# A two-layer attention and recurrence kernel: v goes to its copies by way of DRAM, under a new order list

## The chip, the core and the metric

One core of a Trainium2 chip runs the whole kernel in one launch. The metric is the device time of one execution in microseconds. The engines are TensorE (PE), VectorE (DVE), ScalarE (ACT), GpSimd (POOL) and SyncE (SP, which here only issues DMAs).

## The reference, cut to what matters

64 sequences of 64 tokens and 256 features go through two layers. The first is a cross attention with a feed-forward block (`context` and `x` are the inputs); the second is a recurrent layer with a decay, 32 heads of 8 channels, and a second feed-forward block. The change touches the recurrence of the second layer:

```python
k = (xk @ Wk.T).reshape(B, L, H, S)
v = (xv @ Wv.T).reshape(B, L, H, S)
def step(s, inp):
    k_l, v_l, w_l, r_l = inp
    a = k_l[..., :, None] * v_l[..., None, :]
    out = jnp.einsum('bhs,bhst->bht', r_l, faaaa * a + s)
    s_new = a + w_l[..., None] * s
    return (s_new, out)
```

Each head keeps an 8 x 8 state, so every value of v is multiplied by 8 values of k: v has to stand in 8 places.

## The kernel before

All arrays lie feature-major: 128 partitions, two chunks of features, and the 512 tokens of a group along the free dimension. A group is 8 sequences (`GB`), there are 8 groups (`NG`), numbered 0 to 7 below as in `kv0:7`, the step kv0 of group 7. The attention layer of group g + 1 runs beside the recurrent layer of group g.

**One order list for all engines.** `RUN` (line 138) is a written-out list of steps with their groups, made by a planner. `walk` (line 416) goes through it once for each engine and emits that engine's steps, so each engine runs its own steps in the order in which they stand in the list and waits on semaphores for the others. `WARM` (line 108) gives numbers of filler matmuls, steps `warm0` to `warm9`, that TensorE runs in the last group and whose results nobody reads. Which PSUM bank a step writes, and where ScalarE loads an activation table, follow from the list.

**The recurrence of a group.** TensorE's rk, rv, rr and rg make k, v, r and the gate from mixed inputs (the mixing is `mv0_scale` and its like on VectorE, `mv_add` and its like on GpSimd, with `mg_scale` and `mg_add` for the gate). ScalarE copies k, v and r from PSUM to SBUF (`rk_out`, `rv_out`, `rr_out`; `rv_out` is the function `v1_out`, line 951, which writes `v_sb`). Then eight parts n = 0 to 7 follow:

- `spread` n (line 478, SyncE): two DMAs of 256 KB each copy 16 rows of v to 128 partitions, each row 8 times, from `v_sb` into `vb`. `vb` has two buffers (`NV`), so spread n waits until the kv product n - 2 has read its buffer.
- `kv` n (line 1381, GpSimd, its instruction at line 1392): the product k v into `st`, which has three buffers (`NST`); kv n waits until a fold on TensorE has read part n - 3.
- `seed` n, `scan` n, `read` n on VectorE: the start state, the scan along the tokens (line 1266) and the product with r (line 1277).
- `wkv` m on TensorE (line 734) folds parts 2m and 2m + 1 into PSUM. `add_y0` and `add_y1` on VectorE add it to the bonus term, which comes from `r_u_k` (GpSimd), `bonus` (TensorE) and `bonus_v` (VectorE).

Then come a group norm (`gn_sq`, `ysq_sum`, `gvar`, `gn_rstd`, `gn_norm`), the gate (`gate_g`, `gate`), the output projection `wo`, a layer norm (`ln2_...`, with `ln2_shift`, line 1312) and the second feed-forward (`fr`, `fk`, `fv`, `x3`). `store` (line 493) writes a group's result to DRAM; `ln2_shift` of the next group waits for it.

The wait of `v1_out` on the spreads before (lines 952 and 953) keeps v in place until all eight spreads of the group before have read it.

Of the kernel before, what the change touches and what calls it, by code (L numbers as in the profile page):

```python
# [10 lines left out]
P = 128  # L11
B, T, D = 64, 64, 256
DC = D // P
# [4 lines left out]
N = GB * T  # L18
# [7 lines left out]
HH = RH // DC  # L26
# [33 lines left out]
for _n, _w in C_PARTS:  # L60
# [17 lines left out]
    bonus_full=1, folded=4, gvar_full=1, wo_full=2, mean2_full=1, var2_full=1, fr_full=2, fk_full=2, fv_full=2,  # L78
# [29 lines left out]
WARM = [7, 5, 13, 4, 5, 6, 2, 5, 11, 3]  # L108
# [25 lines left out]
for _i in range(len(WARM)):  # L134
# [166 lines left out]
def bass_attention_rwkv_kernel(nc, tokens, xres_in, mask_in, state_in, weights, vectors, consts, out):  # L301
    with ExitStack() as ctx:  # L302
# [57 lines left out]
        sx2 = sb("sx2", [P, DC, N])  # L360
        xr2 = sb("xr2", [P, DC, N])
        cent2, frt, kk = y, sq_t, xr2


        banks = [ctx.enter_context(nc.psum_tensor(f"bank{i}", [P, N], F32)) for i in range(8)]
        s = {n: ctx.enter_context(nc.semaphore(n)) for n in [*PER, *ONCE]}
# [1103 lines left out]
```

## Time and profile before

| what | us |
|---|---|
| median of 3 runs | 1092.33 (1091.7 to 1094.49) |
| profiled execution, its own time | 1092.3 |
| its span, first to last instruction | 1090.5 |
| TensorE busy | 982.3 |
| VectorE busy | 792.5 |
| ScalarE busy | 582.6 |
| GpSimd busy | 424.1 |

Busy time is a sum over instructions; register, branch, semaphore and DMA-issuing instructions don't count. All filler matmuls count as busy TensorE time. A wait for several semaphores is put down to the one that came last. Where an answer of the timeline merges several instructions into one row, the row gives the start of the first and the time to the end of the last.

### The profile page before, as it was taken

To read this page: it belongs to the slowest core of one execution; us is meant where nothing else is said; L and a number is where in the kernel's file an instruction comes from. 1 tells how busy PE (TensorE), PEld (TensorE's weight loads), DVE (VectorE), ACT (ScalarE), POOL (GpSimd) and SP (SyncE) were. 2 spreads that over 40 slices of the span, in tenths; PEclk is the share of its full clock that TensorE was granted. 3 is DMA by queue.
4 is the path that set the end of the run, shared out by engine and by line. 5 is a ranking of instruction groups with operands and counts; after the bars stand their busy time and mean duration, and the time that the engine had idled before them with its cause. 6 is when DMAs were issued, how large, how long until landed. Compare 5 with 4: busy or idle time off the path is not lost. (4 is left out here: it accounts for less than half of the span.)

```text
span 1090.5 us, 14862 instructions
## 1 busy us (share of the span) xinstructions
PE 982.3 (90%) x5198; PEld 497.1 (46%) x5198; DVE 792.5 (73%) x1071; ACT 582.6 (53%) x1649; POOL 424.1 (39%) x292
## 2 busy tenths in 40 slices
PE   8699799979999899989998799978999799977776
PEld 5445444444434453454444454444544454323443
DVE  1432549877897778876778878768888778978962
ACT  5745854386426864286534973376732893144112
POOL 0410472227341472326432374225530385226400
PEclk9899899989999999989999999989999999988898
DMA  7100236202751053322443044600551035307400
GB/s 301 55 1 1 87 40 85 32 2 29 120 97 49 1 74 46 58 69 36 63 56 85 9 62 52 131 2 1 71 95 32 2 50 67 62 0 97 58 20 20
DMA packets 28330, 60.40 MB, mean 55 GB/s; under 512 B 2944, under 2 KB 4064, under 8 KB 28000
## 3 DMA queue, kind: packets, MB, share of 16 engines
q1 hardware_dynamic: 28256, 59.45, 31.5%
q8 instruction: 42, 0.69, 0.3%
q14 instruction: 32, 0.26, 0.1%
HBM read 21.69 MB, written 4.19 MB: 24 GB/s over the span
## 5 line engine op out<-in xcount | busy, mean ns | idle before, releaser
L1392 POOL TENSOR_TENSOR st<-vb,k_sb 128x1008 f32<-128x1008 f32 x64 | 164.0, 2572 | 262.5 <-PE bank L743 181.9
L1360 POOL TENSOR_TENSOR work<-work,precip 128x512 f32<-128x512 f32 x128 | 133.0, 1065 | 292.9 <-DVE precip L1100 292.8
L850 ACT ACTIVATE work<-bank,nmax 128x128 f32<-128x128 f32 x512 | 179.5, 411 | 84.8 <-DVE nmax L1091 50.1
L1266 DVE TENSOR_TENSOR_SCAN st<-wsh,st 128x512 f32<-128x512 f32 x128 | 190.5, 1530 | 4.6 <-POOL st L1392 3.6
L850 ACT ACTIVATION_READ_ACCUMULATOR work<-bank,nmax 128x1 f32 x512 | 128.5, 251 | 0.0
L1370 POOL TENSOR_TENSOR ring<-ring,xa 128x512 f32<-128x512 f32 x80 | 99.8, 1275 | 50.2 <-DVE ring L1202 46.8
L505 PE MATMUL bank<-ring,wt 128*128 128x512 f32 x256 | 116.2, 599 | 0.4 <-DVE ring L1202 0.4
L505 PE MATMUL bank<-kT,wt 128*128 128x512 f32 x256 | 113.9, 596 | 1.1 <-DVE v_tok L1082 1.1
L632 PE MATMUL bank<-work,wt 128*128 128x512 f32 x256 | 112.8, 595 | 0.0
L1091 DVE TENSOR_REDUCE nmax<-bank 128x4 f32<-128x512 f32 x128 | 79.3, 681 | 29.1 <-PE bank L567 29.0
L1277 DVE TENSOR_TENSOR st<-st,r_sb 128x1024 f32<-128x1024 f32 x64 | 93.3, 1469 | 0.6
L579 PE MATMUL bank<-con,work 128*128 128x128 f32 x512 | 74.3, 291 | 17.2 <-POOL work L1360 7.4
L505 PE MATMUL bank<-h,wt 128*128 128x512 f32 x192 | 87.1, 598 | 2.7 <-DVE y L1227 1.6
L885 ACT ACTIVATE work<-bank,cols 128x512 f32<-128x512 f32 x64 | 43.0, 691 | 82.0 <-PE bank L505 81.9
L861 ACT ACTIVATE work<-bank 128x512 f32<-128x512 f32 x128 | 68.3, 611 | 23.9 <-PE bank L579 23.6
L579 PEld LDWEIGHTS bank<-con,work 128*128 128x128 f32 x512 | 59.0, 148 | 41.5 <-POOL work L1360 27.8
L505 PEld LDWEIGHTS bank<-kT,wt 128*128 128x128 f32 x256 | 47.9, 190 | 64.3 <-issue 57.9
L632 PEld LDWEIGHTS bank<-work,wt 128*128 128x128 f32 x256 | 48.1, 190 | 62.1 <-issue 61.4
L505 PEld LDWEIGHTS bank<-ring,wt 128*128 128x128 f32 x256 | 46.7, 190 | 57.0 <-issue 53.2
L505 PE MATMUL bank<-xr,wt 128*128 128x512 f32 x128 | 61.4, 624 | 2.8 <-DVE xr L1322 2.3
L817 ACT ACT_TABLE_LOAD x48 | 61.6, 1283 | 0.9
L1100 DVE RECIPROCAL precip<-psums 128x4 f32<-128x4 f32 x128 | 18.2, 167 | 56.0 <-ACT work L850 55.6
(132 smaller groups left out, 1473.1 us busy)
## 6 DMA issues: line engine op xcount, KB each, us to landing
vb<-v_sb SPq DMA_DIRECT2D x128, 256.0 KB, 6.2
h<-in_tokens SPq DMA_DIRECT2D x8, 1024.0 KB, 5.8
x<-in_xres SPq DMA_DIRECT2D x8, 512.0 KB, 7.5
result<-xr SPq DMA_DIRECT2D x8, 512.0 KB, 7.3
wt<-in_weights SPq DMA_DIRECT2D x1, 2656.0 KB, 20.5
mask_i<-in_mask SPq DMA_DIRECT2D x8, 256.0 KB, 6.3
wt<-in_weights SPq DMA_DIRECT2D x1, 2048.0 KB, 13.6
wt<-in_weights SPq DMA_DIRECT2D x2, 512.0 KB, 5.0
```

The source lines that it names most:

```text
L505: mm = nc.tensor.matmul(out_tile, weight[:, kc, c * P:(c + 1) * P], moving(kc), start=(kc == 0), stop=(kc == chunks - 1))
L579: mm = nc.tensor.transpose(tile(f"probT{ch}{r}", g)[:, i * P:(i + 1) * P], prob[:, r, i, :], const("ident"))
L632: mm = nc.tensor.matmul(tile(f"mlp{c}", g)[:, :], w("mlp2", HC)[:, kc, c * P:(c + 1) * P], hid[:, kc, :], start=(kc == 0), stop=(kc == HC ...
L817: nc.scalar.preload_act_table_set(LOADS[g, step])
L850: e = nc.scalar.activation(prob[:, r, i, :], tile(f"score{ch}{r}", g)[:, i * KEYS:(i + 1) * KEYS], ACT.Exp, bias=nmax[:, ch % 2, r, i:i + ...
L861: nc.scalar.activation(probT[:, r, :, :].rearrange("p i q -> p (i q)"), tile(f"probT{ch}{r}", g)[:, :], ACT.Copy).then_inc(s["probT_ready" ...
L1091: nc.vector.tensor_reduce(nmax[:, ch % 2, r, :], tile(f"score{ch}{r}", g)[:, :].rearrange("p (i k) -> p i k", k=KEYS), AX.X, ALU.max, nega ...
L1266: scan = nc.vector.tensor_tensor_scan(part(g, n)[:, j, :], wsh[:, c, :, :].rearrange("p b t -> p (b t)"), part(g, n)[:, j, :], 0.0, ALU.mu ...
L1277: nc.vector.tensor_tensor(part(g, n), part(g, n), both(r_sb[:, c, :]), ALU.mult).then_inc(s["rs_ready"], 1)
L1360: nc.gpsimd.tensor_tensor(prob[:, r, :, :], prob[:, r, :, :], precip[:, ch % 2, r, :].unsqueeze(2).broadcast_to([P, CB * DC, KEYS]), ALU.m ...
L1370: nc.gpsimd.tensor_tensor(y, y, xa[:, c, :, 1:T + 1], ALU.add).then_inc(s[f"mixed_{m}"], 1)
L1392: nc.gpsimd.tensor_tensor(part(g, n).rearrange("p j (b t) -> p j b t", b=GB)[:, :, :, 1:T], spread[:, :, :, 0:T - 1], k_of, ALU.mult).then ...
```

## The change

v is stored once per group, in two DMAs of 256 KB by the new step `keep_v`, to a scratch tensor `v_rows` in DRAM (two buffers), and the sixteen spread DMAs of a group read it from there. `v1_out` of the next group waits for these two stores instead of for the spreads; a spread waits for both stores instead of for the half of v that it needs.

```diff
-    bonus_full=1, folded=4, ...
+    v_kept=32, bonus_full=1, folded=4, ...
-WARM = [7, 5, 13, 4, 5, 6, 2, 5, 11, 3]
+WARM = [1, 9, 9, 3, 5, 5, 5, 2, 4, 9, 2]
...
+        v_rows = nc.dram_tensor("v_rows", (2, P, DC, N), F32).ap()
...
+            def keep_v(g):
+                hold(sp, "v_spread0", at("v_spread0", g - 2, 128))
+                hold(sp, "v_spread1", at("v_spread1", g - 2, 128))
+                for c in range(DC):
+                    hold(sp, "v1_ready", at("v1_ready", g, c + 1))
+                    sp.dma_start(v_rows[g % 2, :, c, :], v_sb[:, c, :]).then_inc(s["v_kept"], 16)
+
             def spread(n):
                 c, jc, j0 = PARTS[n]
                 buf = n % NV

                 def step(g):
-                    sp.wait_ge(s["v1_ready"], at("v1_ready", g, jc + 1))
+                    hold(sp, "v_kept", at("v_kept", g, 32))
                     hold(sp, "kv_ready", at("kv_ready", g, n - NV + 1))
                     for j in range(2):
                         row = RH * (j0 + j) + HH * c
-                        src = v_sb[row:row + HH, jc, :]
+                        src = v_rows[g % 2, row:row + HH, jc, :]
...
-            walk({"load_keys": keys, "load_resid": resid, "next_state": next_state, "store": store,
+            walk({"keep_v": keep_v, "load_keys": keys, "load_resid": resid, "next_state": next_state, "store": store,
...
             def v1_out(g):
-                hold(act, "v_spread0", at("v_spread0", g - 1, 128))
-                hold(act, "v_spread1", at("v_spread1", g - 1, 128))
+                hold(act, "v_kept", at("v_kept", g - 1, 32))
                 hold(act, "bv_ready", at("bv_ready", g - 1, 1))
```

The list `RUN` is made anew. It has the same steps, and `keep_v` and one filler step more. On TensorE some sixty steps stand one or a few places from where they stood, on the other engines it is alike; fillers are now 54 matmuls instead of 61. In the last groups the engines' own orders read (cut to where they differ most):

```
TensorE before  mixg:7 rv:7 ln2_var:6 dec:7 rk:7 rr:7 decay:7 warm0 fk:6 fr:6 wkv0:7 bonus:7 rg:7 warm1 wkv1:7 warm2 wkv2:7 fv:6 warm3 wkv3:7
TensorE after   warm0 rv:7 ln2_var:6 mixg:7 dec:7 rk:7 decay:7 rg:7 rr:7 warm1 wkv0:7 bonus:7 warm2 wkv1:7 fr:6 fk:6 warm3 wkv2:7 fv:6 warm4 wkv3:7
ScalarE before  rv_out:7 ln2_rstd:6 rk_out:7 ln2_out:6 dec_tanh:7 rr_out:7 decay_exp:7 fr_tanh:6 fk_sq:6
ScalarE after   rv_out:7 ln2_rstd:6 ln2_out:6 rk_out:7 dec_tanh:7 decay_exp:7 rr_out:7 fk_sq:6 fr_tanh:6
VectorE before  mg_scale:7 ln2_norm:6 seed2:7 ln2_shift:6 scan0:7 scan1:7 read0:7 read1:7 scan2:7 seed3:7 read2:7 scan3:7 ... gate_g:7 read6:7 scan7:7 read7:7 x3:6 add_y1:7 ysq_sum:7 gn_norm:7
VectorE after   ln2_norm:6 mg_scale:7 ln2_shift:6 scan0:7 scan1:7 read0:7 read1:7 scan2:7 seed3:7 bonus_v:7 seed4:7 scan3:7 ... read6:7 scan7:7 read7:7 x3:6 add_y1:7 ysq_sum:7 gate_g:7 gn_norm:7
GpSimd before   mg_add:7 kv0:7 r_u_k:7 kv1:7 kv2:7 kv3:7
GpSimd after    mg_add:7 kv0:7 kv1:7 kv2:7 r_u_k:7 kv3:7
SyncE after     load_resid:4 keep_v:4 store:2 spread0:4 ... load_resid:5 keep_v:5 store:3 spread0:5 ... keep_v:7 spread0:7
```

## Rows read from the trace of the kernel before

**Rows 1.** The page, busy time: engine, us, share of the span, instructions.

```profile
PE 982.3 (90%) x5198; PEld 497.1 (46%) x5198; DVE 792.5 (73%) x1071; ACT 582.6 (53%) x1649; POOL 424.1 (39%) x292
```

**Rows 2.** Windows: length, busy us per engine, granted clock, DMA share, GB/s.

```profile
345.00:465.00 120.00, 111.06 (x605) 54.04 (x603) 92.48 (x127) 69.13 (x193) 53.43 (x36) 0.99 0.33 52
...
950.00:1001.20 51.20, 38.21 (x123) 15.94 (x121) 40.56 (x48) 22.72 (x33) 23.76 (x15) 0.92 0.29 35
1001.20:1045.80 44.60, 36.63 (x121) 18.75 (x122) 42.64 (x38) 4.40 (x8) 14.35 (x5) 0.87 0.42 54
```

**Rows 3.** Waits by engine: who waits for whom, us in total, times, longest.

```profile
PE bank L593 <- ACT work L861: 8.1, 9, 1.1
...
DVE st L1266 <- POOL st L1392: 3.6, 1, 3.6
...
ACT v_sb L957 <- PE bank L505: 5.2, 5, 1.7
...
POOL st L1392 <- DMA vb<-v_sb: 78.2, 19, 13.7
```

**Rows 4.** DMA issues of three short windows: transfer, count, KB each, us to landing.

```profile
vb<-v_sb SPq DMA_DIRECT2D x2, 256.0 KB, 5.4
...
x<-in_xres SPq DMA_DIRECT2D x1, 512.0 KB, 4.4
...
result<-xr SPq DMA_DIRECT2D x1, 512.0 KB, 3.1
```

**Rows 5.** Timeline of ScalarE: start, us, line, operation, shape, count, idle before.

```profile
981.89 0.60 ACT L957 ACTIVATE v_sb<-bank 128x512 f32<-128x512 f32 x1 [1.04 <-PE bank L505]
...
984.52 0.63 ACT L997 ACTIVATE rstd_t<-rstd_t 128x512 f32<-128x512 f32 x1
...
987.99 1.51 ACT L1006 ACTIVATE xa<-y,cols 128x512 f32<-128x512 f32 x2
```

**Rows 6.** Timeline of VectorE, 983 to 1071 us.

```profile
983.77 1.66 DVE L1212 SCALAR_TENSOR_TENSOR ring<-bank,cols,sx 128x256 f32<-128x256 f32 x4 [1.31 <-PE bank L696]
985.35 1.35 DVE L1310 TENSOR_TENSOR y<-y,rstd_t 128x1024 f32<-128x1024 f32 x1
...
989.53 2.79 DVE L1317 TENSOR_TENSOR sx<-xa 128x512 f32<-128x512 f32 x2 [1.75 <-ACT xa L1006]
...
995.75 5.41 DVE L1326 SCALAR_TENSOR_TENSOR sx<-sx,cols,xa 128x512 f32<-128x512 f32 x2
...
1007.82 2.33 DVE L1266 TENSOR_TENSOR_SCAN st<-wsh,st 128x512 f32<-128x512 f32 x2
1012.04 0.18 DVE L1254 COPY st<-state 128x16 f32<-128x16 f32 x1 [1.90 <-PE bank L743]
...
1036.89 1.27 DVE L1220 SCALAR_TENSOR_TENSOR g_sb<-g_sb,bank 128x512 f32<-128x512 f32 x2
...
1045.12 0.68 DVE L1233 TENSOR_TENSOR y<-bank,y 128x512 f32<-128x512 f32 x1
...
1050.29 1.41 DVE L1285 SCALAR_TENSOR_TENSOR y<-y,cols,rstd_t 128x512 f32<-128x512 f32 x2 [2.66 <-ACT rstd_t L984]
...
1070.73 1.41 DVE L1326 SCALAR_TENSOR_TENSOR sx<-sx,cols,xa 128x512 f32<-128x512 f32 x2
```

**Rows 7.** Timeline of GpSimd, 979 to 996 us.

```profile
979.42 9.46 POOL L1370 TENSOR_TENSOR ring<-ring,xa 128x512 f32<-128x512 f32 x7 [0.18 <-DVE ring L1202]
988.84 2.33 POOL L1392 TENSOR_TENSOR st<-vb,k_sb 128x1008 f32<-128x1008 f32 x1
991.85 3.31 POOL L1378 TENSOR_TENSOR ring<-r_sb,k_sb 128x512 f32<-128x512 f32 x2 [0.68 <-ACT r_sb L964]
```

**Rows 8.** Timeline of TensorE, 1001 to 1014 us.

```profile
1001.22 6.26 PE L505 MATMUL bank<-sx,wt 128*128 128x512 f32 x8 [5.62 <-DVE sx L1326]
...
1010.84 1.06 PE L743 MATMUL bank<-st,con 128*32 128x512 f32 x8
1011.83 1.98 PE L730 MATMUL bank<-ring,con 128*128 128x512 f32 x4
```

More of the change, by code:

```diff
@@ L77 @@
     mean1_full=1, var1_full=1, t_full=2, m_full=8, mg_full=2, dec_full=1, w_full=2, rk_full=2, rv_full=2, rr_full=2, rg_full=2,
-    bonus_full=1, folded=4, gvar_full=1, wo_full=2, mean2_full=1, var2_full=1, fr_full=2, fk_full=2, fv_full=2,
+    v_kept=32, bonus_full=1, folded=4, gvar_full=1, wo_full=2, mean2_full=1, var2_full=1, fr_full=2, fk_full=2, fv_full=2,
     mask_ready=1, rsum_ready=1, x1sum_ready=1, sq1sum_ready=1, ysum_ready=1, x2sum_ready=1, sq2sum_ready=1, qx_ready=2, kT_ready=4, v_ready=4, max_ready=16, sum_ready=16, recip_ready=16, prob_ready=16,
```

239 rows, old and new, of tables (DRAINER, RUN) are left out of this document.

## Prediction

> **What bounds the kernel now.** I read the page first: TensorE is busy 90% of the span [rows 1]. Then the windows, because a mean over the run hides where the limit changes. In a middle group TensorE works 111 of 120 us and VectorE only 92; from 950 us on no next group feeds TensorE: in 950 to 1001 it works 38 of 51 us, and from 1001.2 to 1045.8 VectorE works 42.6 of 44.6 us while TensorE's share includes filler matmuls [rows 2]. So there are two regimes: a body whose length is TensorE's work plus waits at hand-offs, and a tail, the last group's recurrence, set by VectorE. The waits by engine come third, to see what v's spreading costs today. GpSimd's kv products wait 78.2 us for spread DMAs, in 19 places, but VectorE waits for a kv product once, 3.6 us, and ScalarE's write of v waits for TensorE alone (5.2 us), never for the spreads [rows 3]. The spread is slow and almost nobody who matters waits for it. Last the DMA view: a pair of 256 KB spreads with nothing beside it lands 5.4 us after issue, as a median of the two; a 512 KB load from DRAM took 4.4 us and a 512 KB store to DRAM 3.1 us [rows 4].
>
> The profiled execution took 1092.3 us for a span of 1090.5; the median of the runs shown is 1092.33, so a change of the span is added to 1092.3 as it is.
>
> **The DMAs, in the tail.** Added per group: two stores of 256 KB, and one more DMA wait before the first spread. v's second half is written at 982.5 [rows 5]. The two stores together move what the 3.1 us store moved, so they have landed by 985.6 at the latest; the lower bound is half of that. Spread 0 (512 KB in two DMAs) from DRAM takes 4.4 us if it behaves as the x load (990.0), or at least 5.4 if the rate belongs to the destination rather than to the source (991.0 and more). I take 4.4, the row with the same 2 KB pieces and the same direction. kv0:7 began at 988.84 [rows 7]; after the change it can begin at 990.0 to 991, and its 2.33 us end at 992.3 to 993.4. Its reader scan0:7 stands behind ln2_shift:6 on VectorE, which ended at 995.75 + 5.41 = 1001.16 [rows 6]. The work that hides this delay is ln2_shift:6; without that cover the tail would be 1.2 us longer. In the body scans wait for kv only in the one 3.6 us case, so shorter spreads give nothing there directly: I cost the DMAs at zero, with -3.6 and +1.2 as bounds.
>
> The SyncE queue: keep_v:g waits for v1_ready:g, and everything behind it waits too. What is new behind it and not a spread is store:2 and store:3, which now follow keep_v:4 and keep_v:5. VectorE's ln2_shift of the next group needs that store; it stands after the write of v in its group, and a 3.1 us store is short against the 11.6 us that ln2_shift:6 took from 989.53 to 1001.16 [rows 4, 6]. Cost zero; if the store were late VectorE would stop for up to about 3 us, once or twice. ScalarE's changed wait removes nothing, since the old one never bound [rows 3].
>
> **The new order, in the tail.** This is where the time moves.
> - gate_g:7 leaves the saturated stretch: 1.27 us at 1036.89. It now stands behind ysq_sum:7, where VectorE waits 2.66 us for ScalarE's rstd before gn_norm:7 [rows 6]. -1.27; zero if its tanh came late, but that is done long before.
> - fr:6 and fk:6 no longer stand ahead of wkv0:7. Now fk begins at 1001.22, wkv0 gets TensorE at 1010.84, and VectorE idles 1.90 us at 1012.04 because seed3 needs wkv0 [rows 6, 8]. read1 ends where scan2 begins, at 1007.8, and could release it at once. That wait goes. Next in line is bonus_v:7, moved up to stand behind seed3: it needs wkv0 (1.06) and bonus (1.98), 3.04 us after read1 [rows 8], while scan2 and seed3 fill 2.33 and 0.18 [rows 6]. 0.53 is left: -1.90 + 0.53 = -1.37.
> - bonus also needs r_u_k:7, which now stands behind kv2:7, and rr:7, now behind rg:7. kv2's spread waits for kv0: 992.3 + 4.4 = 996.7, kv2 to 999.0, r_u_k 3.31 more [rows 7], so 1002.3; it is needed about 1008.6 (read1 near 1007.5 plus wkv0). Cover 6 us, and 4 if spreads still take 5.4 or more.
> - ln2_shift:6 starts earlier. ScalarE's ln2_out:6 now stands ahead of rk_out:7. The rstd is ready at 984.52 + 0.63 = 985.15 [rows 5]; ln2_norm (1.35) to 986.5, ln2_out (1.51) to 988.0, and mg_scale (1.66) fits beside it to 988.16. So ln2_shift starts near 988.2 and not at 989.53 [rows 5, 6]: -1.3.
> - Against it: mg_scale later pushes the last piece of mg_add:7, some 1.35 us of GpSimd (9.46 us for seven pieces), into ln2_shift [rows 7]. VectorE pays for GpSimd beside it: the last pair of ln2_shift took 5.41 us there and 1.41 in the last group without GpSimd; the three pairs, about 4.2 us free, took 11.6 [rows 6]. So 0.64 us are lost per GpSimd microsecond: +0.9. The kv and r_u_k work is the same in sum; moving it inside VectorE's busy stretch I take as zero.
>
> Sum: -1.27 - 1.37 - 1.3 + 0.9 = -3.0, so 1092.3 - 3.0 = 1089.3. By bounds: about -5 if the exchange of GpSimd's work falls well, about 0 if the two moves on TensorE and ScalarE give nothing.
>
> The Trainium skill, "SBUF — State Buffer", section "Who interferes with whom", says that a VectorE instruction with two SBUF inputs and a GpSimd instruction that reads SBUF hold a shared port exclusively, and the later one fully blocks. By that rule the +0.9 is +1.35 and the sum -2.6, 1089.7; the trace agrees in direction, with 0.64 us lost per microsecond instead of 1.
>
> The rest of the chain, from ysq_sum:7 to the last store, keeps its instructions; fr_tanh:7 and fk_sq:7 change places, and the last fv still comes last. Filler matmuls fall from 61 to 54 and stand where TensorE has nothing else. ScalarE's table loads, counted from both order lists, stay 48.
>
> **The new order, in the body.** Some sixty TensorE steps move by one or two places. There TensorE's own work is unchanged, so only hand-offs can change; a typical one costs 0.9 us (8.1 us in 9 waits for ScalarE's copies) [rows 3]. The trace cannot say which way; zero, with one hand-off more or less per group as bounds: 8 x 0.9 = 7.2.
>
> **Rivals.**
> 1. TensorE becomes last in the tail. fr:6 and fk:6 now stand between wkv1:7 and wkv2:7. At the slow price of 6.26 us for eight matmuls [rows 8] these two and fv take 18.8; with wkv1 and wkv3 (1.06 each), ScalarE's square and the filler before wkv3 I estimate 24 us after read3. VectorE's work until add_y1:7 needs wkv3 is some 22 us by estimate: four scans at 2.33, four reads at half a scan each, x3 and small steps of 4, and three kv products beside them, 3 x 2.33 x 0.64. It costs about 2: 1091.3. For it: fk:6 took 6.26 after a wait, and the granted clock of that stretch was 0.87, a mixture of its two levels, 1.2 and 2.4 GHz [rows 2]. Against it: the pair now follows fillers and wkv1 directly. Chance 0.18.
> 2. The change doesn't do what it says: spreads from DRAM are as slow as from SBUF. Then kv0 and kv1 come 1 to 3 us later, behind the cover computed above, and VectorE may wait about 1 us for kv0: 1090.3. Chance 0.06.
> 3. Body hand-offs removed: one fewer per group, 1089.3 - 7.2 = 1082.1, or half of it. For it: TensorE has such waits in every group. Chance 0.18.
> 4. Slower: body hand-offs added. A TensorE step set one place earlier, ahead of an operand that is not ready, stops all behind it. One more per group is 1089.3 + 7.2 = 1096.5. It decides once more than seven such waits are added, since 1095.6 is the bound of a measurable loss. For it: GpSimd, ScalarE and VectorE all release TensorE within a microsecond in the attention steps [rows 3]. Chance 0.18.
> The forecast has the remaining 0.40.
>
> **How the numbers follow.** 0.3% (about 3.3 us) is what a measurement of this kernel can tell from no change; faster means below 1089.05, slower above 1095.6. The forecast lies on the edge: of its 0.40 some 0.22 fall below it; with rival 3 (0.18) and a few hundredths of the others faster has 0.44. Slower is rival 4 with a tail of nothing else: 0.18. Same: 0.38. The range takes in rivals 1, 2 and most of 3 and 4: 1082.5 to 1096.5.
>
> **What would show it.** After: VectorE's stretch from ln2_shift:6 to add_y1:7 about 3 us shorter than before (989.53 to 1045.80, 56.3 us [rows 6]); no wait of about 1.9 us before seed3:7; gate_g:7 in the gap before gn_norm:7; spreads landing within about 3 to 4.5 us of issue; GpSimd's wait for DMA far below 78 us; VectorE's wait for kv no longer than before. If VectorE idles for kv0:7, or TensorE's wkv3:7 comes after x3:6, the tail is wrong; if the tail is shorter and the time is not, the body took it.

## The result and the profile after

The changed kernel takes 1098.36 us as a median of 6 runs (1096.98 to 1104.02), beside 1091.35 us (6 runs) for the kernel before. The recorded ratio is 1.0077, 95% interval 1.0057 to 1.0096 (the two medians alone give 1.0064). It is slower, where "faster" had the largest chance and 1089.3 us was forecast, and it lies 1.9 us above the range. The profiled execution took 1098.2 us for a span of 1096.4, against 1092.3 and 1090.5 before: 5.9 us of span to find. In the medians and ratios of this document three executions are left out that were far slower than all others of their kernel (1186.95 us in e6, 2489.0 in e10, and 1293.13 in the kernel before beside e5 to e8).

The page after: busy time as in [rows 1], and the DMA queue (packets, MB, share of 16 engines' span).

```profile
PE 981.1 (89%) x5184; PEld 495.2 (45%) x5184; DVE 799.7 (73%) x1071; ACT 583.4 (53%) x1649; POOL 424.7 (39%) x292
...
q1 hardware_dynamic: 30560, 63.64, 17.8%
```

The waits after, which answer to [rows 3].

```profile
POOL st L1401 <- DMA vb<-v_rows: 40.6, 12, 6.4
...
DVE st L1275 <- POOL st L1401: 12.2, 6, 4.2
...
PE bank L515 <- DVE attn L1121: 8.3, 3, 5.1
PE bank L515 <- DVE xr L1331: 8.2, 3, 4.0
```

The DMA issues of the whole span after: transfer, count, KB each, median us to landing.

```profile
vb<-v_rows SPq DMA_DIRECT2D x128, 256.0 KB, 3.6
...
v_rows<-v_sb SPq DMA_DIRECT2D x16, 256.0 KB, 2.0
```

The transfers do what the change says. A spread lands in 3.6 us, where the whole span before has 6.2, and GpSimd's wait for them falls from 78.2 to 40.6 us. Yet VectorE is busy 7.2 us longer with the same instructions, waits 12.2 us for kv products instead of 3.6, and TensorE waits 8.3 us in three places for `attn` (2.5 us in one place before) and 8.2 us in three for the second pair of `ln2_shift` (2.3 us in one before). The longest is 5.1 us, for the step `pv3_out`, which writes `attn`.

**Where the time went.** The last addition of a group's attention layer, `x1_1` (line 1165 before, 1174 after), cuts the span into a head (up to `x1_1:0`), a body of seven periods and a tail. Windows over the body, first of the kernel before, then after; columns as in [rows 2].

```profile
102.34:954.99 852.65, 790.91 (x4314) 394.16 (x4308) 669.42 (x897) 488.82 (x1416) 369.26 (x252) 0.98 0.33 53
```

```profile
98.11:962.38 864.27, 792.88 (x4314) 395.37 (x4308) 674.97 (x900) 489.78 (x1416) 371.38 (x252) 0.97 0.17 55
```

The head is 4.2 us shorter (102.3 to 98.1), the body 11.6 longer (852.7 to 864.3), the tail 1.4 shorter: -4.2 + 11.6 - 1.4 = 6.0, the 5.9 of the span but for rounding. The head is no gain of the change: the runs below that share the new list end it anywhere from 97.9 to 103.3 us. In the body TensorE works only 2.0 us more, so 9.6 of the 11.6 us are idle TensorE. One period has most of it: `x1_1:4` to `x1_1:5` grows from 130.8 to 140.5, 9.7 us; the six others together grow by 1.9.

In that period, VectorE before, around `ln2_shift:3` (columns as in [rows 6]):

```profile
644.67 3.43 DVE L1317 TENSOR_TENSOR sx<-xa 128x512 f32<-128x512 f32 x2 [1.63 <-ACT xa L1006]
648.14 1.41 DVE L1322 SCALAR_TENSOR_TENSOR xr<-sx,cols,xa 128x512 f32<-128x512 f32 x2
649.59 1.42 DVE L1326 SCALAR_TENSOR_TENSOR sx<-sx,cols,xa 128x512 f32<-128x512 f32 x2
650.91 0.48 DVE L1110 TENSOR_SCALAR attn<-bank,con 128x256 f32<-128x256 f32 x1
```

and GpSimd before:

```profile
645.21 2.35 POOL L1392 TENSOR_TENSOR st<-vb,k_sb 128x1008 f32<-128x1008 f32 x1 [1.12 <-ACT k_sb L949]
650.74 2.46 POOL L1392 TENSOR_TENSOR st<-vb,k_sb 128x1008 f32<-128x1008 f32 x1 [3.18 <-DMA vb<-v_sb]
654.87 2.65 POOL L1392 TENSOR_TENSOR st<-vb,k_sb 128x1008 f32<-128x1008 f32 x1 [1.68 <-DMA vb<-v_sb]
```

and TensorE before, where fr:3, v0:6 and then `out:5` follow without a pause:

```profile
650.10 3.70 PE L505 MATMUL bank<-xr,wt 128*128 128x512 f32 x8
653.64 3.62 PE L544 MATMUL bank<-wt,h 128*128 128x256 f32 x16
657.09 3.60 PE L505 MATMUL bank<-attn,wt 128*128 128x512 f32 x8
```

The same steps after, VectorE:

```profile
646.72 3.44 DVE L1326 TENSOR_TENSOR sx<-xa 128x512 f32<-128x512 f32 x2 [1.59 <-ACT xa L1015]
650.19 4.39 DVE L1331 SCALAR_TENSOR_TENSOR xr<-sx,cols,xa 128x512 f32<-128x512 f32 x2
654.62 4.36 DVE L1335 SCALAR_TENSOR_TENSOR sx<-sx,cols,xa 128x512 f32<-128x512 f32 x2
...
659.41 0.48 DVE L1121 SCALAR_TENSOR_TENSOR attn<-bank,con,attn 128x256 f32<-128x256 f32 x1
```

GpSimd after:

```profile
647.24 5.11 POOL L1401 TENSOR_TENSOR st<-vb,k_sb 128x1008 f32<-128x1008 f32 x2 [1.07 <-ACT k_sb L959]
652.31 3.40 POOL L1387 TENSOR_TENSOR ring<-r_sb,k_sb 128x512 f32<-128x512 f32 x2
655.67 2.77 POOL L1401 TENSOR_TENSOR st<-vb,k_sb 128x1008 f32<-128x1008 f32 x1
```

and TensorE after, from rg:4 to `out:5`:

```profile
651.14 3.70 PE L515 MATMUL bank<-ring,wt 128*128 128x512 f32 x8
659.95 6.15 PE L515 MATMUL bank<-attn,wt 128*128 128x512 f32 x8 [5.10 <-DVE attn L1121]
```

Before, GpSimd stood still for 3.18 us while its next spread arrived, and in that gap VectorE ran the last two pairs of `ln2_shift` in 1.4 us each. After, kv0, kv1, r_u_k and kv2 of group 4 run from 647.2 to 658.4 without a pause, and the same pairs take 4.4 us each: `ln2_shift:3` takes 12.3 us instead of 6.3. `pv3_out:5` stands behind it on VectorE, and `out:5` on TensorE waits for that: 5.10 us of idle TensorE, and then eight matmuls in 6.15 us instead of 3.60, at a lower clock. The granted clock (third number from the end in the windows after) is 0.82 in the 5.11 us in which TensorE had no work, 0.60 in `out:5`, nearer to the lower of its two levels (1.2 and 2.4 GHz), and 1.00 behind it.

```profile
654.84:659.95 5.11, 0.01 (x2) 0.01 (x1) 5.08 (x5) 0.60 (x1) 3.59 (x2) 0.82 0.14 45
659.95:666.10 6.15, 6.15 (x9) 2.70 (x10) 4.13 (x5) 0.00 (x0) 0.00 (x0) 0.60 0.23 85
666.10:672.10 6.00, 6.00 (x15) 2.65 (x15) 5.96 (x7) 1.66 (x2) 0.00 (x0) 1.00 0.00 0
```

That is 5.1 + 2.55 = 7.65 of the 9.7 us. So the wait for the spreads, which looked like pure idling, had kept GpSimd off instructions of VectorE for which TensorE waits.

### The profile page after: what moved, and what is told of

It is laid out like the page before. It is cut to its first block and busy times, and to the rows that moved or that the text cites. A ratio compares the mean times of both kernels' runs of the same rounds, so it can differ in the third digit from the quotient of the medians.

```text
span 1096.4 us, 14801 instructions
## 1 busy us (share of the span) xinstructions
PE 981.1 (89%) x5184; PEld 495.2 (45%) x5184; DVE 799.7 (73%) x1071; ACT 583.4 (53%) x1649; POOL 424.7 (39%) x292
## 3 DMA queue, kind: packets, MB, share of 16 engines
q1 hardware_dynamic: 30560, 63.64, 17.8%
## 5 line engine op out<-in xcount | busy, mean ns | idle before, releaser
L1275 DVE TENSOR_TENSOR_SCAN st<-wsh,st 128x512 f32<-128x512 f32 x128 | 187.5, 1508 | 14.9 <-POOL st L1401 12.2
L515 PE MATMUL bank<-kT,wt 128*128 128x512 f32 x256 | 113.8, 596 | 0.0
L1286 DVE TENSOR_TENSOR st<-st,r_sb 128x1024 f32<-128x1024 f32 x64 | 87.8, 1382 | 0.5
L871 ACT ACTIVATE work<-bank 128x512 f32<-128x512 f32 x128 | 68.0, 613 | 17.8 <-PE bank L589 17.7
L515 PE MATMUL bank<-xr,wt 128*128 128x512 f32 x128 | 64.1, 648 | 9.0 <-DVE xr L1331 8.2
```

What stands on the lines that cost most here:

```text
L515: mm = nc.tensor.matmul(out_tile, weight[:, kc, c * P:(c + 1) * P], moving(kc), start=(kc == 0), stop=(kc == chunks - 1))
L871: nc.scalar.activation(probT[:, r, :, :].rearrange("p i q -> p (i q)"), tile(f"probT{ch}{r}", g)[:, :], ACT.Copy).then_inc(s["probT_ready" ...
L1275: scan = nc.vector.tensor_tensor_scan(part(g, n)[:, j, :], wsh[:, c, :, :].rearrange("p b t -> p (b t)"), part(g, n)[:, j, :], 0.0, ALU.mu ...
L1286: nc.vector.tensor_tensor(part(g, n), part(g, n), both(r_sb[:, c, :]), ALU.mult).then_inc(s["rs_ready"], 1)
```

## The experiments

My theory A was that GpSimd's products now collide with `ln2_shift`, and that the faster spreads cause it (the pauses are gone). The first rival, B, was that the new order list alone costs the time; C, later, that the protection of `ln2_shift` alone brings a gain, whatever the path of v. Ratios are to the kernel before, measured on the same chip in the same session.

| run | path of v | list | GpSimd waits for ln2_shift | median us | ratio, 95% interval |
|---|---|---|---|---|---|
| before | SBUF | old | no | 1090.34 to 1091.35 by session | 1 |
| after | DRAM | new | no | 1098.36 | 1.0077 (1.0057 to 1.0096) |
| e1 | DRAM | old | no | 1096.09 | 1.0047 (1.0028 to 1.0066) |
| e2 | SBUF | new | no | 1092.57 | 1.0016 (0.9995 to 1.0037) |
| e3 | DRAM | new | kv0 waits | 1081.48 | 0.9915 (0.990 to 0.993) |
| e4 | DRAM | old | kv0 waits | 1093.05 | 1.0026 (1.0013 to 1.0039) |
| e5 | SBUF | old | kv0 waits | 1097.66 | 1.0062 (1.0039 to 1.0086) |
| e6 | DRAM | old, mg_add ahead | kv0 waits | 1089.79 | 0.9996 (0.9982 to 1.001) |
| e7 | SBUF | new | kv0 waits | 1098.75 | 1.0072 (1.0049 to 1.0094) |
| e8 | DRAM | new | kv0:4 only | 1092.58 | 0.9997 (0.997 to 1.0025) |
| e9 | DRAM | new | kv1 waits | 1079.06 | 0.989 (0.9854 to 0.9925) |
| e10 | DRAM | new | kv0 waits for half | 1079.05 | 0.9893 (0.9859 to 0.9927) |
| e11 | DRAM | new, v0:6 moved | no | 1099.45 | 1.0082 (1.0066 to 1.0098) |
| e12 | as e1 | old | no | 1092.71, one run | none |

**e1: the DRAM path under the old list.**

```diff
 # the changed kernel
-RUN, WARM of the changed kernel
+RUN, WARM of the kernel before, with keep_v:g put just ahead of group g's first spread
```

> The order list and the fillers of the kernel before, v going by DRAM, each keep_v just ahead of its group's first spread. Theory A (spreads that land sooner let GpSimd run kv0, kv1, kv2 back to back beside ln2_shift of the group before, both engines slow each other and TensorE waits for fr and fk): slower than before, 1094 to 1100, some ln2_shift some 3 to 6 us longer than before. Theory B (the new order list costs the time by itself): as before, 1089 to 1093.

It took 1096.09 us: 5.7 us over the kernel before, inside A's interval. The spreads from DRAM shorten GpSimd's pauses under the old list too. GpSimd in e1, the place of the rows above:

```profile
640.80 2.34 POOL L1401 TENSOR_TENSOR st<-vb,k_sb 128x1008 f32<-128x1008 f32 x1 [1.13 <-ACT k_sb L959]
644.21 2.46 POOL L1401 TENSOR_TENSOR st<-vb,k_sb 128x1008 f32<-128x1008 f32 x1 [1.06 <-DMA vb<-v_rows]
647.30 2.88 POOL L1401 TENSOR_TENSOR st<-vb,k_sb 128x1008 f32<-128x1008 f32 x1 [0.63 <-DMA vb<-v_rows]
```

and VectorE in e1:

```profile
643.73 3.49 DVE L1331 SCALAR_TENSOR_TENSOR xr<-sx,cols,xa 128x512 f32<-128x512 f32 x2
647.25 3.48 DVE L1335 SCALAR_TENSOR_TENSOR sx<-sx,cols,xa 128x512 f32<-128x512 f32 x2
```

The pauses shrink from 3.18 and 1.68 us to 1.06 and 0.63, and the two pairs grow from 1.4 to 3.5 us each, with the list unchanged: that the faster spreads stretch `ln2_shift:3` is shown (10.5 us instead of 6.3). That this makes the 5.7 us is not, since the profiled execution of e1 took 1092.7 us, and its period `x1_1:4` to `x1_1:5` 132.0, only 1.2 over before. TensorE loses little there, because in the old list fr:3 and v0:6 stand ahead of `out:5`: fr:3 waits 1.51 us, and `out:5` comes without a wait.

```profile
647.27 3.70 PE L515 MATMUL bank<-xr,wt 128*128 128x512 f32 x8 [1.51 <-DVE xr L1331]
```

**e12: the kernel of e1 again, for the profile of another execution.** Nothing is changed in it.

> The kernel with v by way of DRAM under the old list once more, for the profile of another execution: the earlier profiled execution took 1092.7 us, 3.4 under the median of 1096.1, and could not show the whole loss. Theory: ln2_shift:3 takes 10 to 11 us again (pauses of GpSimd before kv1:4 and kv2:4 of about 1 us) and the time is 1094 to 1098; the further loss stands in the first group or in the periods after x1_1:5. Rival: the loss in the median is no mechanism of one place; then the time is 1091 to 1099 with periods that agree with the first look within 1 us but for the first group's end.

It took 1092.71 us, below the theory's interval, with `ln2_shift:3` at 10.4 us again and the period at 130.8. The other periods agree with those of the first profile within 0.6 us, the tail within 0.7, much as the rival had it. Neither profile holds the loss that the median shows; the timed runs of e1 spread from 1091.57 to 1099.62. What the longer executions do differently stays open.

**e2: the new list with v from SBUF.**

```diff
 # the kernel before
-RUN, WARM of the kernel before
+RUN, WARM of the changed kernel, without keep_v
```

> The new order list and fillers, spreads read v from SBUF as before, no keep_v. Theory A: the 7 us are gone, 1086 to 1092, and ln2_shift:3 takes about 6 us as before instead of 12. Theory B: 1095 to 1100 as the changed kernel.

1092.57 us, 0.6 above A's interval, and a ratio of 1.0016 with an interval that takes in 1 and lies below that of the change: the list alone does not cost the time that the change costs, and B falls. But A's number for `ln2_shift:3`, about 6 us, was wrong: 10.2. In the new list kv0:4 and kv1:4 come late enough for their spreads to be there even from SBUF, so the list removes the first pause by itself; what the slow spread still gives is a pause of 0.9 us before kv2:4. The period is 135.5 us: +4.7 by the list alone in this place, +1.2 by the DRAM path alone (e1), +9.7 by both. How the loss divides between the two parts stays open: the medians give the DRAM path 5.7 us and the list 2.2, while the bodies of the single profiled executions give the DRAM path 0.4 us (853.0) and the list 6.1 (858.7).

**e3: the changed kernel, and kv0 of a group waits for the end of ln2_shift of the group before.**

```diff
                 def step(g):                                   # kv(n), GpSimd
                     pool.wait_ge(s["k_ready"], at("k_ready", g, c + 1))
+                    if n == 0:
+                        hold(pool, "xk2_ready", at("xk2_ready", g - 1, 2))
```

> The changed kernel, with one more wait: kv0 of a group starts on GpSimd only when ln2_shift of the group before is done. Theory A: faster than the changed kernel by 4 to 9 us, 1089 to 1094, ln2_shift near its free 4.2 us in every group. Theory B: as the changed kernel or slower, 1097 to 1103, since GpSimd only loses time.

1081.48 us: 16.9 us under the changed kernel, more than A's 4 to 9, and faster than the kernel before. B falls here too. By line, VectorE in the changed kernel (busy us, mean ns, idle before):

```profile
L1331 DVE SCALAR_TENSOR_TENSOR xr<-sx,cols,xa 128x512 f32<-128x512 f32 x16 | 24.4, 1567 | 0.3
L1335 DVE SCALAR_TENSOR_TENSOR sx<-sx,cols,xa 128x512 f32<-128x512 f32 x16 | 21.3, 1370 | 0.3
```

and in e3:

```profile
L1331 DVE SCALAR_TENSOR_TENSOR xr<-sx,cols,xa 128x512 f32<-128x512 f32 x16 | 11.3, 749 | 0.3
L1335 DVE SCALAR_TENSOR_TENSOR sx<-sx,cols,xa 128x512 f32<-128x512 f32 x16 | 11.3, 749 | 0.3
```

Each instruction costs 0.75 us when GpSimd is held off. How the stretch of `ln2_shift:g` goes with the period in which it lies (from `x1_1:g+1` to `x1_1:g+2`), in us of each kernel's profiled execution:

| ln2_shift of | after: it, period | e3: it, period | e10: it, period |
|---|---|---|---|
| group 0 | 9.2, 119.5 | 5.2, 113.8 | 7.2, 114.0 |
| group 1 | 5.3, 130.3 | 5.3, 129.3 | 5.3, 129.3 |
| group 2 | 5.5, 123.7 | 4.2, 125.3 | 6.3, 124.9 |
| group 3 | 12.3, 140.5 | 4.2, 130.4 | 6.3, 130.4 |
| group 4 | 8.2, 118.1 | 4.2, 115.6 | 6.3, 115.6 |
| group 5 | 11.0, 118.2 | 6.0, 116.1 | 8.1, 115.6 |

The four periods whose `ln2_shift` takes over 8.1 us are, against e3, those that lengthen most, by 2.1 to 10.1 us; e10, with up to 8.1 us, loses nothing.

**e8: the same wait in the one place.**

```diff
+                    if n == 0 and g == 4:
```

> The changed kernel with the wait in one group only: kv0:4 waits for ln2_shift:3, which took 12.3 us in the changed kernel and 6.3 before. Theory A: 4 to 8 us faster than the changed kernel, 1090 to 1094. Rival (the loss is spread over all groups or comes from elsewhere): less than 2 us faster, 1096 to 1099.

1092.58 us, 5.8 under the changed kernel, inside A's 4 to 8. `ln2_shift:3` takes 4.2 us and the period falls from 140.5 to 130.4, 0.4 under before: that the 9.7 us of this period come from the collision there is shown. The scatter is wide (1083.04 to 1096.9 over ten runs), and the profiled execution is the slowest of them.

**e9 and e10: how much of ln2_shift must be kept free.** In e9 kv1 waits for the end of `ln2_shift`, in e10 kv0 waits for its second pair only.

```diff
-                    if n == 0:                                 # e3
-                        hold(pool, "xk2_ready", at("xk2_ready", g - 1, 2))
+                    if n == 1:                                 # e9
+                        hold(pool, "xk2_ready", at("xk2_ready", g - 1, 2))
+                    if n == 0:                                 # e10
+                        hold(pool, "xr2_ready", at("xr2_ready", g - 1, 2))
```

> The changed kernel; kv0 may run beside ln2_shift, kv1 and what follows it on GpSimd wait until ln2_shift of the group before is done. Theory A (each kv product beside ln2_shift costs it about its own length in part): one product of 2.33 us is left beside it, so ln2_shift takes 5.5 to 7 us and the time lies between e3 (1081.5) and the changed kernel (1098.4), nearer e3: 1081 to 1088. Rival (the wait helps by making GpSimd wait at all, for instance by thinning out DMAs): as e3 or as the changed kernel, whichever, with ln2_shift unchanged at 8 to 12 us.

> The changed kernel; kv0 waits only for the first four of ln2_shift's six instructions (fr's operand is then ready, fk's two instructions may meet kv0 and kv1). Theory A, with fr's operand as what TensorE waits for: near e3, 1081 to 1087, ln2_shift 5 to 8 us. If fk's operand is as urgent: 1088 to 1094.

1079.06 and 1079.05 us, a little below what was expected of both. `ln2_shift` takes 7.1, 5.3, 5.5, 6.3, 6.3 and 8.1 us in groups 0 to 5 of e9, more in group 5 than the 5.5 to 7 I expected, and the time is no worse than e3's (the intervals overlap): one kv beside it costs nothing that can be measured at the end, the run of several does. These are the fastest versions of the study, 1.1% under the kernel before. Against it, e10's body is 9.1 us shorter (843.6 and 852.7), 3.4 in the period after `x1_1:1`, 2.6 in the next and 5.1 in the last; which steps give that was not traced.

**e4, e5 and e7: the wait without the other parts.** The edit of e3 on e1 (e4), on the kernel before (e5) and on e2 (e7).

> The old list, v by DRAM, and the wait of kv0 for ln2_shift of the group before. Theory A: faster than the same without the wait, 1086 to 1092. Theory B: no faster than before, 1091 to 1096.

> The kernel before, spreads from SBUF, old list, with the wait of kv0 for ln2_shift of the group before. Theory A (kv products beside ln2_shift cost the time, and the wait pays only where nothing urgent stands behind kv0 on GpSimd; in the old list mg_add:2, mg_add:6 and r_u_k:6 do): no gain, 1089 to 1094. Theory C (the wait is good whatever the list and the transfer): 1080 to 1086.

> The new list with spreads from SBUF and the wait. Theory A says contention was the price and not the transfer itself. If the faster spreads are worth something once kv0 waits, this is 3 to 8 us slower than the same with v by DRAM, 1084 to 1090, since kv2 then waits about 3 us longer for its copy in each group; if they are worth nothing, 1080 to 1083.

A missed in all three. e4 is 3.0 us under e1, at 1093.05, and not below the kernel before; B's 1091 to 1096 hold it. e5 is slower than the kernel before (1097.66), against A's 1089 to 1094 and C's 1080 to 1086: C falls. e7, at 1098.75, lies above all that was expected, 17.3 us slower than e3, though `ln2_shift` takes the same 4.2 to 6.0 us in both. What differs stands in the waits, of e3 first, then of e7:

```profile
POOL st L1403 <- DMA vb<-v_rows: 35.8, 10, 6.7
...
DVE st L1275 <- POOL st L1403: 21.7, 10, 4.5
```

```profile
POOL st L1395 <- DMA vb<-v_sb: 83.3, 16, 12.4
DVE st L1267 <- POOL st L1395: 42.2, 11, 9.0
```

`vb` has two buffers, so spread 2 is issued only when kv0 has read its buffer. A kv0 that waits delays all later spreads, and with 6.2 us per spread the scans wait for it: 42.2 us of VectorE's time instead of 21.7. GpSimd in e5 at group 4 shows the first of these waits, 4.73 us before kv2; in e3 the same kv2, behind r_u_k, waits for nothing. In e5 the scans wait 10.2 us for kv products, beside 3.6 in the kernel before, and its profile loses 4.3 us in the period after `x1_1:3` and 4.2 in the last one; what makes these two was not traced.

```profile
652.02 4.62 POOL L1394 TENSOR_TENSOR st<-vb,k_sb 128x1008 f32<-128x1008 f32 x2 [4.93 <-DVE sx L1326]
661.38 3.02 POOL L1394 TENSOR_TENSOR st<-vb,k_sb 128x1008 f32<-128x1008 f32 x1 [4.73 <-DMA vb<-v_sb]
```

So the DRAM path and the wait turn each other's sign under the new list: the DRAM path costs 5.8 us without the wait (1098.36 to 1092.57) and brings 17.3 with it (1098.75 to 1081.48). Under the old list they do so too, with 5.7 and 4.6 us. The kernel before differs by 1 us at most between the sessions of these runs.

**e6: why e4 stays behind e3.** In the old list mg_add:2 and mg_add:6 stand behind kv0 on GpSimd and are held up by the wait. e6 is e4 with both ahead of kv0.

```diff
-    ... kv0:2 ... mg_add:2 ...   kv0:6 ... mg_add:6 ...
+    ... mg_add:2 kv0:2 ...       mg_add:6 kv0:6 ...
```

> As e4 (old list, v by DRAM, kv0 waits), with mg_add:2 and mg_add:6 set ahead of kv0:2 and kv0:6. Theory A: the last two groups no longer lose what the wait took from rg; 1083 to 1089, 4 us or more under e4. Rival: the rest of the new list makes the difference between e3 and e4; 1091 to 1095.

1089.79 us: 3.3 under e4, between theory and rival and decided for neither. In the profiles the last period, which holds `mg_add:6`, falls from 123.0 us in e4 to 118.7, and the other periods change by less than 1 us. The two additions are a small part of the 11.6 us between e4 and e3; the rest is somewhere in the sixty moved steps and was not traced.

**e11: TensorE's order before out:5.** Ahead of `pv3:5` the new list has `v0:6`, and `fr:3` stands behind `out:5`; in the old list `fr:3` and `v0:6` lie between `pv3:5` and `out:5`. I supposed that `out:5` had lost its cover, and moved `v0:6` back.

```diff
-    ... rk:4 v0:6 pv3:5 rg:4 out:5 fk:3
+    ... rk:4 pv3:5 rg:4 v0:6 out:5 fk:3
```

> The changed kernel with one step moved on TensorE: v0:6 (3.6 us) from ahead of pv3:5 to behind rg:4, so that 7.3 us of other matmuls stand between pv3:5 and out:5, as much as in the kernel before, and not 3.7. Theory: the loss in the period from x1_1:4 to x1_1:5 (140.5 us instead of 130.8) is out:5 waiting for pv3_out:5, which stands behind the stretched ln2_shift:3; the new list took away the cover. Then the wait of 5.1 us before out:5 falls to 1.5 to 2, out:5 takes less than 6.15 us, the period falls to 133 to 137 and the time to 1091 to 1096. Rival: the cover does not matter, because everything else in VectorE's queue behind ln2_shift:3 is as late; then the wait moves to another TensorE step and the time stays at 1096 to 1101.

TensorE in e11, at `out:5`:

```profile
656.12 6.31 PE L515 MATMUL bank<-attn,wt 128*128 128x512 f32 x8 [5.13 <-DVE attn L1121]
```

The wait is 5.13 us, unchanged, and the time 1099.45 us. My working was wrong: `v0:6` was ahead of `out:5` in both versions, so moving it only moves `pv3:5`, and `out:5` is released by the end of `ln2_shift:3` either way. The step that did change sides is `fr:3`. It needs the second pair of `ln2_shift`, ready at 654.6 in the changed kernel, just when TensorE ran dry at 654.84; in front of `out:5` it would fill 3.6 of the 5.1 us. That is argued from the rows, not tried; it fits e1 and e2, with the same stretch of `ln2_shift:3` (10.5 and 10.2 us) and a period 1.2 us longer under the old order, 4.7 under the new one.

## Why the prediction was wrong, point by point

**The DMAs at zero: this step failed.** "In the body scans wait for kv only in the one 3.6 us case, so shorter spreads give nothing there directly: I cost the DMAs at zero, with -3.6 and +1.2 as bounds." The sizes were right: spreads land in 3.6 us (3 to 4.5 forecast), the stores in 2.0, GpSimd's wait is halved. One sign that I had named came out the other way, VectorE's wait for kv (12.2 us, not 3.6). What was missed is what a released engine does next. The 78.2 us of [rows 3] were read as a wait that nobody who matters feels; in the kernel before 3.18 us of it were all that kept kv1:4 off `ln2_shift:3`. (The new list takes that pause away by itself, as e2 shows; the DRAM path then takes the 0.9 us before kv2:4.) I had the price in hand, 0.64 us lost per GpSimd microsecond [rows 6], and charged it in the tail alone. With it, 11.3 us of products beside a 4.2 us `ln2_shift` come to +7.2 us; measured 12.3 - 4.2 = 8.1. The bound of +1.2 was the delay of kv0 only, so the collision lay outside it.

**The order in the body at zero: wrong in mechanism.** "The trace cannot say which way; zero, with one hand-off more or less per group as bounds." e2 agrees with zero in the time (1.0016, interval across 1). That agreement is in part luck: in the one place followed, the new order takes fr:3 away from in front of `out:5`, and the period is 4.7 us longer with v still from SBUF. Nor does the unit hold, 0.9 us per hand-off: the loss of the change was one hand-off of 5.1 us and a slow stretch behind it, in one group.

**Rival 4 has the sign.** Slower by TensorE steps that wait for an operand, 1096.5; the kernel took 1098.4. The mechanism, an operand that isn't ready at a step which stops all behind it, is seen at `out:5`. Its cause is the stretched `ln2_shift` (e8 takes the stretch away, and the loss of the period goes) together with the order: in e1, with nearly the same stretch under the old order, `out:5` doesn't wait. e11 moved only `v0:6` and so does not speak against the order. Rival 3 is not seen, rival 2 is refuted by the landing times.

**The tail: forecast -3.0, measured -1.4.** VectorE after, the places of [rows 6]:

```profile
995.16 2.98 DVE L1326 TENSOR_TENSOR sx<-xa 128x512 f32<-128x512 f32 x2
998.17 5.44 DVE L1331 SCALAR_TENSOR_TENSOR xr<-sx,cols,xa 128x512 f32<-128x512 f32 x2
1003.64 1.42 DVE L1335 SCALAR_TENSOR_TENSOR sx<-sx,cols,xa 128x512 f32<-128x512 f32 x2
1004.98 8.75 DVE L1275 TENSOR_TENSOR_SCAN st<-wsh,st 128x512 f32<-128x512 f32 x4
...
1020.89 1.22 DVE L1236 TENSOR_TENSOR y<-v_sb,bank 128x1024 f32<-128x1024 f32 x1 [0.51 <-PE bank L740]
...
1041.83 0.18 DVE L1263 COPY st<-state 128x16 f32<-128x16 f32 x1 [1.21 <-PE bank L753]
...
1053.52 1.28 DVE L1229 SCALAR_TENSOR_TENSOR g_sb<-g_sb,bank 128x512 f32<-128x512 f32 x2
1056.26 1.42 DVE L1294 SCALAR_TENSOR_TENSOR y<-y,cols,rstd_t 128x512 f32<-128x512 f32 x2 [1.47 <-ACT rstd_t L993]
```

- gate_g:7 went into the gap before gn_norm:7 and fits: right, -1.27.
- The wait before seed3:7 is gone, and 0.51 us is left before bonus_v:7, where 0.53 was forecast: -1.39. That the wait goes was right; the 0.51 is luck. wkv0 and bonus took 1.64 and 3.06 us on TensorE instead of 1.06 and 1.98, and seed3, beside kv3:7, took 2.23 us instead of 0.18, so the wait's two sides grew by about the same.
- ln2_shift:6 starts 32.8 us after `x1_1:7` instead of 34.5: -1.7 for the forecast -1.3, right in kind. The stretch I feared there (+0.9) went the other way: it takes 9.9 us, not 11.6, -1.7, since kv2:7 and r_u_k:7 no longer run beside it.
- "The kv and r_u_k work is the same in sum; moving it inside VectorE's busy stretch I take as zero" failed: kv2:7 and r_u_k:7 now lie beside scan0:7 and scan1:7, four instructions that take 8.75 us instead of 4.56: +4.2.
- Rival 1 is there in part: seed7:7 waits 1.21 us for wkv2:7, which stands behind fk:6 and its square: +1.2.

The stretch from `ln2_shift:6` to add_y1:7 was to be 3 us shorter than 56.3. That text counted the earlier start in, which lies ahead of the stretch, and it came out at 56.6: -1.27 - 1.39 - 1.7 + 4.2 + 1.2 = +1.0, less 0.7 in small things. With the earlier start, -1.7, the tail is 1.4 us shorter.

**The stores at zero: right.** No store held up VectorE: before line 1331, which waits for it, VectorE idles 0.3 us over the whole span; what `ln2_shift` loses it loses inside its instructions.

## What to carry to other kernels

A wait that costs nothing may be protecting something: before a transfer or an engine off the critical path is made faster, look up what its user will run beside in each stage, and charge the collision there, not only where the change was made. Protect the exposed instructions by an explicit wait instead of by a slow transfer: here, under the new list, the faster path was worth -17 us with such a wait and +6 without. Two parts of a change can turn each other's sign: the DRAM path alone, the new list alone and the wait alone were each slower than the kernel before or not to be told from it, and all three together were faster.

## What the runs showed of the hardware that I had not expected

- **VectorE beside GpSimd.** Line 1331 in the changed kernel over all groups (count, min/median/max ns), and the kv product on GpSimd:

```profile
L1331 DVE SCALAR_TENSOR_TENSOR xr<-sx,cols,xa x16: 743/752/2829, 265.7 to 1075.9; 128x512 f32<-128x512 f32 x16
```

```profile
L1401 POOL TENSOR_TENSOR st<-vb,k_sb x64: 2317/2350/3403, 153.8 to 1041.9; 128x1008 f32<-128x1008 f32 x64
```

  VectorE's instruction becomes up to 3.8 times as long, GpSimd's at most 1.5 times. Where a single product runs beside a pair of VectorE instructions, the pair ends just after the product: at 648.10, after a kv0:4 that ended at 647.56 (before), and at 647.22 and 650.73, after products that ended at 646.67 and 650.18 (e1). The pair takes 3.4 to 3.5 us instead of 1.4, so VectorE stands nearly still until the product is over. GpSimd waits as well when it comes second: kv2:4 takes 2.77 us in the changed kernel, 0.45 over the shortest product. The Trainium skill, "SBUF — State Buffer", section "Who interferes with whom", has the shared port as an exclusive lock, where the later instruction blocks fully. The rows agree with that nearly in full, and better than the prediction's 0.64 us lost per GpSimd microsecond suggests. That price, like the 0.72 of `ln2_shift:3` (8.1 of 11.3 us) and the 0.61 of the scans in the tail (4.2 of 6.9), divides by GpSimd times that hold its own waiting for VectorE. At the shortest times of the changed kernel, 2.32 us for each of three products and 1.27 for each of the two instructions of r_u_k, GpSimd's work beside `ln2_shift:3` is 9.5 us, and the loss is 0.85 of it. One after another the two would take 4.2 + 9.5 = 13.7 us; 12.3 were measured, so a little still overlaps.
- **Spreading from DRAM is cheaper than from SBUF here.** 256 KB, each of 16 rows eight times, to landing, as medians over the span: 6.2 us from `v_sb`, 3.6 from `v_rows`. The queue moves more bytes (63.64 MB instead of 59.45) in 17.8% of its engines' span instead of 31.5%.
- **The head scatters.** Kernels with the same list end `x1_1:0` between 97.9 and 103.3 us. So the spans of single profiled executions can't settle a difference of some 3 us. The periods behind the head repeat better: in e1 and e12, two executions of one kernel, they agree within 1.2 us.
